# Mixture routing joined to its norm: logits interleaved with the turns, two lists merged by one maximum, shrinking search rounds

**Trace summary.** The page is one execution under the profiler, slowest core; times in us unless marked ns, Lnnn a source line. Parts: engine busy times, 40 slices in busy tenths (PEclk is TensorE's granted clock), DMA queues, the critical chain, the costliest instruction groups (busy, mean ns, idle before and its releaser), DMA issues. The chain is left out here.

```text
span 4420.8 us, 75366 instructions
## 1 busy us (share of the span) xinstructions
PE 3863.7 (87%) x26574; PEld 3348.4 (76%) x26574; DVE 2670.7 (60%) x5892; ACT 1496.7 (34%) x4491; POOL 1028.2 (23%) x1686
## 2 busy tenths in 40 slices
PE   6999999996678999998799999987768599997675
PEld 5888888885546999997499999966545389996454
DVE  6777777775876555555755555583463355555632
ACT  3444444443544222222522222243212244443122
POOL 1111111110011333332033333302027500000175
PEclk9999999997788999999899999988889799998898
DMA  1000000000010100001100000000349600002497
GB/s 61 9 10 9 10 9 10 10 2 29 29 41 20 34 33 33 33 33 28 49 20 30 33 33 33 33 29 10 117 114 257 169 1 1 1 1 78 122 250 179
DMA packets 148588, 221.89 MB, mean 50 GB/s; under 512 B 26025, under 2 KB 102505, under 8 KB 147578
## 3 DMA queue, kind: packets, MB, share of 16 engines
q1 hardware_dynamic: 123194, 174.72, 12.5%
q0 software_dynamic: 25152, 44.06, 4.9%
HBM read 182.22 MB, written 36.50 MB: 49 GB/s over the span
## 5 line engine op out<-in xcount | busy, mean ns | idle before, releaser
L1594 PE MATMUL ssm_pBC<-ssm_x_inner_high,ssm_w_bc_high 128*128 128x256 f32 x2304 | 701.2, 304 | 8.7 <-DVE ssm_w_bc_low L1759 8.7
L1594 PE MATMUL ssm_pBC<-ssm_x_inner_low,ssm_w_bc_high 128*128 128x256 f32 x2304 | 643.0, 279 | 0.0
L1594 PE MATMUL ssm_pBC<-ssm_x_inner_high,ssm_w_bc_low 128*128 128x256 f32 x2304 | 641.6, 278 | 0.0
L1594 PEld LDWEIGHTS ssm_pBC<-ssm_x_inner_high,ssm_w_bc_high 128*128 128x128 f32 x2304 | 436.5, 189 | 11.5 <-issue 8.9
L1594 PEld LDWEIGHTS ssm_pBC<-ssm_x_inner_low,ssm_w_bc_high 128*128 128x128 f32 x2304 | 437.4, 190 | 2.4
L1594 PEld LDWEIGHTS ssm_pBC<-ssm_x_inner_high,ssm_w_bc_low 128*128 128x128 f32 x2304 | 435.8, 189 | 0.0
L2396 POOL DMA_INDIRECT x_rows<-moe_exp_out,moe_token_of_slot x128 | 203.1, 1587 | 74.3 <-issue 35.2
L874 POOL TENSOR_TENSOR attn_a_oss_eps<-attn_a_oss,attn_a_eps_o 128x4 f32<-128x4 f32 x64 | 13.4, 209 | 877.0 <-ACT attn_a_on L779 877.0
L2387 POOL DMA_INDIRECT moe_exp_xe<-xn_rows,moe_token_of_slot x128 | 133.4, 1042 | 266.4 <-issue 148.4
L313 POOL TENSOR_TENSOR ssm_carrier<-all_ones 128x1 f32<-128x1 f32 x96 | 43.0, 448 | 637.1 <-PE ssm_pG L1617 637.1
L1742 ACT ACTIVATE ssm_BC<-ssm_pBC,ssm_bc_bias_now 128x256 f32<-128x256 f32 x96 | 45.5, 474 | 422.3 <-PE ssm_pBC L1594 422.3
(11 more groups left out here) (522 smaller groups left out, 12197.4 us busy)
## 6 DMA issues: line engine op xcount, KB each, us to landing
moe_w<-in_w13T SPq DMA_DIRECT2D x128, 352.0 KB, 4.1
ssm_w_bc<-in_xw_bc SPq DMA_DIRECT2D x78, 512.0 KB, 5.5
moe_w<-in_w2T SPq DMA_DIRECT2D x128, 192.0 KB, 4.9
attn_a_w_stage<-in_w_qkvg SPq DMA_DIRECT2D x56, 128.0 KB, 2.1
xn_rows<-moe_first_xn SPq DMA_DIRECT2D x2, 2560.0 KB
x_rows<-moe_route_zero_rows SPq DMA_DIRECT2D x2, 2176.0 KB, 8.7
x_rows<-all_x SPq DMA_DIRECT2D x2, 2048.0 KB, 8.6
all_x<-x_rows SPq DMA_DIRECT2D x8, 512.0 KB, 4.9
```

Of the source, the lines that this page charges most:

```text
L1594: last = mm(pBC[q][:, h, :], ws[w_part][:, k, h, :], xm[x_part][:, k, ds((m % HB) * SEQ, SEQ)], start=(k + h + w_part + x_part == 0), stop ...
```

**Timings so far.**

| stretch | first mixture layer | second |
|---|---|---|
| first turn of the norm to last logit | 3147.7 to 3169.6 | 4044.2 to 4067.0 |
| last logit to first round | 3169.7 to 3182.0 | 4067.0 to 4079.4 |
| 16 rounds of 1024 columns beside the shared expert | 3182.0 to 3252.2 | 4079.4 to 4149.9 |
| 16 rounds of 256 columns, VectorE busy in the 18 us about them | 15.10 us | 14.79 us |

**Task.**

```python
def _L1_ffn_ref(x, gate_w, w1, w2, w3, sw1, sw2, sw3):   # 64 experts, TOPK 6, CAPACITY 128
    ...
    logits = xf @ gate_w.T
    scores = jax.nn.softmax(logits, axis=-1)
    gate_vals, idx = jax.lax.top_k(scores, TOPK)
    ...
    fe = idx.reshape(-1)
    ft = jnp.repeat(jnp.arange(N), TOPK)
    onehot = (fe[:, None] == jnp.arange(E)[None, :]).astype(jnp.int32)
    pos = jnp.take_along_axis(jnp.cumsum(onehot, axis=0) - 1, fe[:, None], axis=1)[:, 0]
    keep = pos < CAPACITY
    buf = jnp.full((E, CAPACITY), N, dtype=jnp.int32)
    buf = buf.at[fe, pos].set(ft.astype(jnp.int32), mode='drop')
    ...
    xe = xpad[buf]
    h = jax.nn.silu(jnp.einsum('ecd,eid->eci', xe, w1)) * jnp.einsum('ecd,eid->eci', xe, w3)
    ye = jnp.einsum('eci,edi->ecd', h, w2)
    ...
    z = jax.nn.silu(xf @ sw1.T) * (xf @ sw3.T) @ sw2.T
    return (routed + z).reshape(Bb, Tt, D)
```

**Patch.** The norm and the route become one program: `norm_block` takes a `then`, whose parts each engine runs after its part of the norm. The turns use four PSUM banks of the shared expert. TensorE computes the logits of tile t - 3 right after the turns of tile t. VectorE takes `scores(0)` ahead of `softmax_max(1)`. Round n of the search leaves out the first 8n columns. The 16 rounds over both lists are replaced by one elementwise maximum of the first list with the second reversed. The steps of the shared expert are spread over the 30 gaps by a proportion.

```diff
-def norm_block(nc, g, layer, ..., load=None, make=None):
+def norm_block(nc, g, layer, ..., load=None, make=None, then=None):
...
-    ring = 4
+    ring, behind = 4, 3
...
-        ps = [s.ps(f"ps{i}", [P, KD, P]) for i in range(ring)]
+        ps = [s.ps(f"ps{i}", [P, KD, P]) for i in range(ring)] if then is None else then.turns
...
             @block.tensor
             def _(pe):
-                for t in range(TILES):
-                    pe.wait_ge(xr_ready, t + 1)
-                    wait(pe, stored, (t - ring + 1) * KD)
-                    for k in range(KD):
-                        last = nc.tensor.transpose(ps[t % ring][:, k, :], normed(t)[:, k * P:(k + 1) * P], g.ident[:])
-                    last.then_inc(turned, 1)
+                for t in range(TILES if then is None else TILES + behind):
+                    if t < TILES:
+                        pe.wait_ge(xr_ready, t + 1)
+                        wait(pe, stored, (t - ring + 1) * KD)
+                        for k in range(KD):
+                            last = nc.tensor.transpose(ps[t % ring][:, k, :], normed(t)[:, k * P:(k + 1) * P], g.ident[:])
+                        last.then_inc(turned, 1)
+                    if then and t >= behind:
+                        pe.wait_ge(stored, (t - behind + 1) * KD)
+                        then.logits(pe, t - behind)
+                if then:
+                    then.tensor(pe)
...
             def _(act):
...
                 act.wait_ge(stored, TILES * KD)
+                if then:
+                    then.scalar(act)
...
-            norm_block(nc, g, layer, keep=xn[:, :, 0:D])
-            route_block(nc, g, a, f"{layer}_route", xn, xn_rows, x_rows, idx, weights)
+            route = route_parts(nc, g, a, f, xn, xn_rows, x_rows, idx, weights)
+            norm_block(nc, g, layer, keep=xn[:, :, 0:D], then=route)
...
+    def logits(pe, t):
+        r, u = divmod(t, U)
+        wait(pe, loaded, 0 if t else 16)
+        for k in range(KD):
+            last = nc.tensor.matmul(R[r][:, u * NE:(u + 1) * NE], g.xT[:, k, t * P:(t + 1) * P], gwT[:, k, :],
+                                    start=(k == 0), stop=(k == KD - 1))
+        if u == U - 1:
+            last.then_inc(logits_out, 1)
...
         def beside():
             asked[0] += 1
-            if asked[0] % 16 and done[0] < beside_steps:
+            while done[0] * 30 < beside_steps * asked[0]:
                 shared_step(done[0])
                 done[0] += 1
...
-                        largest = V.max(top8, values[n % 2][:, 0:width])
+                largest = V.max(top8, values[n % 2][:, n * 8:width])
...
-                        n_left = st.mark(V.match_replace(values[(n + 1) % 2][:, 0:width], top8, values[n % 2][:, 0:width], 0.0))
+                n_left = st.mark(V.match_replace(values[(n + 1) % 2][:, n * 8:width], top8, values[n % 2][:, n * 8:width], 0.0))
...
         softmax_max(0)
-                softmax_max(1)
         scores(0)
+        softmax_max(1)
         choose(0)
...
         descend(val, U * P, found, found_ready)
         dve.wait_ge(found_ready, 1)
-                st.mark(V.tensor_copy(both[0][:, 0:CAP], found[0:NE, :]))
         dve.wait_ge(moved, 1)
-                st.done(V.tensor_copy(both[0][:, CAP:2 * CAP], R[0][0:NE, 0:CAP]))
-                descend(both, 2 * CAP, merged, merged_ready)
+        V.tensor_tensor(merged[:], found[0:NE, :], R[0][0:NE, 0:CAP][:, ::-1], ALU.max).then_inc(merged_ready, 1)
```

More of the change, by code:

```diff
@@ L116, with __init__ @@
 class SharedParts:
-    def __init__(self, sync, gate_up, project, tanh, hidden, add, y_added, rounds, tiles, chunks):
+    def __init__(self, sync, gate_up, project, tanh, hidden, add, y_added, turns, rounds, tiles, chunks):
         self.sync, self.gate_up, self.project, self.tanh = sync, gate_up, project, tanh
         self.hidden, self.add, self.y_added = hidden, add, y_added
-        self.rounds, self.tiles, self.chunks = rounds, tiles, chunks
+        self.turns, self.rounds, self.tiles, self.chunks = turns, rounds, tiles, chunks
+class RouteParts:
+    def __init__(self, turns, sync, gpsimd, logits, tensor, scalar, vector):
+        self.turns, self.sync, self.gpsimd, self.logits = turns, sync, gpsimd, logits
+        self.tensor, self.scalar, self.vector = tensor, scalar, vector
 class Shared:
@@ L169, with norm_block @@
 NT = TILES // 2
-def norm_block(nc, g, layer, second=None, scale=None, bias=None, residual=False, keep=None, load=None, make=None):
+def norm_block(nc, g, layer, second=None, scale=None, bias=None, residual=False, keep=None, load=None, make=None, then=None):
     halves = range(2)
-    ring = 4
+    ring, behind = 4, 3
     POOL_TILES = 6
@@ L197, in _ @@
                     load(sp)
+                if then:
+                    then.sync(sp)
             @block.vector
@@ L244, in _ @@
                     dve.wait_ge(added_late, TILES - POOL_TILES)
+                if then:
+                    then.vector(dve)
             @block.gpsimd
@@ L277, in _ @@
                     pool.wait_ge(added, POOL_TILES)
+                if then:
+                    then.gpsimd(pool)
             @block.tensor
             def _(pe):
-                for t in range(TILES):
-                    pe.wait_ge(xr_ready, t + 1)
-                    wait(pe, stored, (t - ring + 1) * KD)
-                    for k in range(KD):
-                        last = nc.tensor.transpose(ps[t % ring][:, k, :], normed(t)[:, k * P:(k + 1) * P], g.ident[:])
-                    last.then_inc(turned, 1)
+                for t in range(TILES if then is None else TILES + behind):
[8 more added lines that the diff above has]
+                        then.logits(pe, t - behind)
+                if then:
+                    then.tensor(pe)
             @block.scalar
@@ L2075, in load, with route_parts @@
         self.nc.sync.dma_start(self.w2[i][:].rearrange("p k n -> p (k n)"), self.a["w2T"][e]).then_inc(self.loaded[i], 16)
-def route_block(nc, g, a, layer, xn, xn_rows, x_rows, idx, weights):
+def route_parts(nc, g, a, s, xn, xn_rows, x_rows, idx, weights):
     U = TILES // 2
     two = range(2)
[L2083 to L2183, removed]
-                V = nc.vector
-                def softmax_max(r):
-                    dve.wait_ge(logits_out, r + 1)
-                    V.tensor_reduce(nm[:, r * U:(r + 1) * U], R[r][:].rearrange("p (u e) -> p u e", e=NE), AX.X, ALU.max,
-                                    negate=True).then_inc(max_ready, 1)
-                def scores(r):
-                    c = slice(r * U, (r + 1) * U)
-                    dve.wait_ge(exp_ready, r + 1)
-                    st.done(V.reciprocal(rs[:, c], sm[:, c]))
-                    st.done(V.tensor_tensor(sc[:, :, r, :], e[:, :, r, :], rs[:, c].unsqueeze(2).to_broadcast([P, U, NE]), ALU.mult))
-                    V.tensor_copy(xn[:, c, D:D + NE], sc[:, :, r, :]).then_inc(scores_ready, 1)
-                def choose(r):
-                    for u in range(U):
-                        st.mark(V.max(top[:, r * U + u, :], sc[:, u, r, :]))
-                    st.wait(st.n)
-                    st.done(V.memset(top[:, r * U:(r + 1) * U, TOPK:8], 2.0))
-                    for u in range(U):
-                        st.mark(V.match_replace(left[:, u, r, :], top[:, r * U + u, :], sc[:, u, r, :], -1.0))
-                    st.wait(st.n)
-                steps_each = shared.tiles + shared.chunks
-                beside_steps = shared.chunks + steps_each * (shared.rounds - 1) + shared.tiles
-                asked, done = [0], [0]
-                def shared_step(i):
-                    if i < shared.chunks:
-                        shared.hidden(dve, 0, i)
-                        return
-                    c, q = divmod(i - shared.chunks, steps_each)
-                    if c == shared.rounds - 1:
-                        shared.add(dve, c, q)
-                    elif q % 2 == 0:
-                        shared.add(dve, c, q // 2)
-                    else:
-                        shared.hidden(dve, c + 1, q // 2)
-                def beside():
-                    asked[0] += 1
-                    if asked[0] % 16 and done[0] < beside_steps:
-                        shared_step(done[0])
-                        done[0] += 1
-                def descend(values, width, out, ready):
-                    for n in range(CAP // 8):
-                        top8 = out[:, n * 8:(n + 1) * 8]
-                        largest = V.max(top8, values[n % 2][:, 0:width])
-                        if n == CAP // 8 - 1:
-                            largest.then_inc(ready, 1)
-                            return
-                        n_max = st.mark(largest)
-                        beside()
-                        st.wait(n_max)
-                        n_left = st.mark(V.match_replace(values[(n + 1) % 2][:, 0:width], top8, values[n % 2][:, 0:width], 0.0))
-                        beside()
-                        st.wait(n_left)
```

(187 more changed lines are left out.)

**Effect.** The kernel now needs 0.88% less time.

The changed kernel takes 4389.89 us (median of four, 4381.25 to 4392.81); the kernel before, timed beside it, takes 4427.47 us. The ratio is 0.9912 with a 95% interval of 0.9895 to 0.9929: 37.6 us less.

The account below looks back on a forecast made before the run. The prediction took the single chain of engines from the norm to the gather indices, in two routing stretches, as the bound: 29.8 + 8 + 2.4 = 40 us less, so 4386 us, range 4374 to 4397.

Parts of the forecast that it names:

- the three terms: On the two routing stretches: merge 29.8 us, head 8 us, narrower search rounds 2.4 us less, each for two layers.
- the largest term: Merge: one maximum of about 0.28 us replaces the second list's copy and sixteen rounds; 14.9 us per layer, 29.8 for two.
- The head, forecast at 8 us for both layers: Turns and logits: interleaved they need at least 18.7 us instead of 21.9; 4 us less per layer, 8 for two.
- unless the clock changes: Condition on turns and logits: interleaved, the same work needs at least 5.68 + 13.01 = 18.7 us unless TensorE's clock changes.
- The search, forecast 1.2 us shorter per layer: Search rounds: fewer columns would save 2.0 us per layer, partly only lengthening waits; counted 1.2 us, 2.4 for two.
- The way to the other side: Search: clock left at half after interleaved turns and logits, some 47 us more per layer, about 4480 us; slower: chance 0.02.

**Why the prediction was right, and which of its terms were mis-sized.**

The forecast was 4386 us with a range of 4374 to 4397; the kernel took 4389.89 us, 37.6 us less than before where 40 were forecast. By stretch, in the profiled pair, the three terms measured 29.9, 6.6 and -3.0 us, 33.5 together where 40.2 were forecast (that pair as a whole differs by 29.8, as its experts took 3.5 longer); the other 4 us of the 37.6 lie in how single executions differ, and no profile places them. So the largest term was right, and that the whole came so near is partly luck. Each mixture layer is read in four stretches: the head (from the norm's first statistics to the first MAX8 of the 1024-column search), the search beside the shared expert, the merge to the gather indices, and the experts.

- **The main cause.** The forecast's largest term said that the sixteen rounds over both lists lie bare on the chain of engines, and that one maximum in their place saves 14.9 us per layer. Measured: from the search's last MAX8 to the gather indices 16.76 us became 1.88 and 1.78 us, 29.9 us for both layers. With the maximum alone in the kernel before, the time fell by 28.2 us (4422.27 to 4394.06); with the rounds put back into the changed kernel, only 9.4 us of its gain were left (4412.90). The gain reaches the end because nothing else runs beside those rounds: in the 18 us about them TensorE was busy 0.8 us, ScalarE and GpSimd not at all, and the DMA share was 0.00.
- **No cost of the lists' new order was seen.** The second half's tokens now come reversed in the lists. The experts' stretch took 230.6 to 231.5 us with sorted lists in the changed kernel, and 228.9 to 234.4 us with unsorted ones over twelve layers of five kernels; with sorted lists in the kernel before 229.9 and 233.3 us. The 3.5 us by which it was longer in the profiled pair lie inside this spread.
- **The head, forecast at 8 us for both layers, came to 6.6 us, partly by luck.** The forecast took TensorE's work as 5.68 + 13.01 = 18.7 us, and as the gain the waiting between turns and logits, 3.2 us in one layer and 3.8 in the other, which it rounded up to 4 each. Turns and logits took 19.35 us, the stretch behind the last logit 12.1 us (12.4 before), and both heads together lost 6.6 us. But the 13.01 us were themselves a figure at a clock of 0.54, and the forecast's condition "unless the clock changes" turned out to be the largest unknown: the same interleaved code took 33.6 us or 39.5 us for the head, with the granted clock at full from 3.0 to 3.7 us after the first turn or at half throughout. The term came out near because the clock stayed at half in both profiled heads; at full clock in both, heads of 33.6 us would have made it some 18 us. Six of eight interleaved heads were at half, which could account for single times of the changed kernel 8 to 12 us apart (4381.25 beside 4389.53 to 4392.81); this is not shown, as only the execution of 4392.81 us, with both heads at half, has a profile.
- **The interleaving is not what made the head shorter.** With the logits after all turns, in the same joined program, four heads of four took 34.1 to 35.0 us, and the kernel 4374.49 us. So the joined program has this gain without the interleaving. Where it lies can be read: against the first head of the kernel before, the wait of 3.2 us ahead of the logits is gone and the logits take 7.26 us at full clock in place of 13.01 at 0.54, while the turns take 1.0 us more (6.72 in place of 5.68). So the clock weighs more than the wait that the forecast counted. Whether the missing barrier or the earlier load of the gate weights ended the wait was not tried apart. Running the logits three tiles behind the turns gave back some 5 us of this per layer whenever the clock stayed at half.
- **The search, forecast 1.2 us shorter per layer, became 1.5 us longer: the mis-sized term, with its sign wrong.** The forecast foresaw that narrower rounds partly only lengthen VectorE's waits for ScalarE's tanh. That half is right: with all 1024 columns everywhere the search from the fourth of the shared expert's twelve silus on is 1 us longer (43.13 + 11.28 us against 42.94 + 10.51), not the 2.0 us of the summed widths, and the kernel no slower than can be timed (ratio 0.9909 against 0.9912). What it missed is TensorE's clock at the search's beginning: it was 0.63 and then 0.81 where it had been 0.72 and then 1.00, and VectorE reached the shared expert's fourth silu after 18.26 us in place of 15.80. With matmuls of no use that filled TensorE's gaps ahead of the search, the clock stayed at 1.00 and 0.99 and the search took 67.55 and 68.45 us in place of 71.71 and 72.02. That the clock makes the slow beginning is shown; that the change causes it is not: five of six searches behind interleaved logits had it, one of four behind the head of the kernel before, and one of four with the logits after all turns in the joined program.
- **The way to the other side.** The forecast's strongest case for a slower kernel had the clock at half through the whole search, 47 us more per layer. The direction was seen, the size was not: the clock was back at 1.00 some 18 us into the search, and 2.46 us were lost.

The Trainium skill, "TensorE: Matmul & The Clock Gate", Part 1, section "What's actually happening", says that the clock is set by how busy TensorE has lately been, half when idle and full when kept busy. The search agrees: with the idle time of 4.04 us cut to 0.59 us the clock stayed at 1.00 instead of falling to 0.63. The head disagrees: TensorE was busy for all of the 19.4 us of turns and logits at 0.50, in six interleaved heads of eight, and the very same instructions rose to full clock in the other two. The measurement decides; what tells the two apart was not found.

**What to carry to other kernels.**

Two lists that are already in descending order need no second search: one elementwise maximum of the first with the reversed second gives the largest half as a set, and where the order inside the set is free, all the rounds on the bare chain go. Before narrowing an instruction in a loop with other engines, look for a wait behind it; here 1.9 us of shorter rounds per layer brought 1. A figure for TensorE's work that is read from a trace holds for the clock of that stretch: the 13.01 us of logits that the forecast took as work were 7.26 us at full clock. When TensorE's work is joined or interleaved, read the granted clock of the stretch in more than one execution, since the same code can run at either level.

**What was not expected of the hardware.**

- The same 97 turns and logits, interleaved, take 11.68 us at a mean granted clock of 0.87 and 19.37 us at 0.50, in two layers of one execution. Busy all the time, TensorE stayed at 0.50 for the 19.35 us of turns and logits. With the 32 turns first, with short waits for VectorE between them, and the 64 logits behind them, it rose 3.0 to 5.5 us after the first turn in four of four cases (mean 0.89 and 0.80 in the timed run).
- In the kernel before, the turns alone ran at a mean of 0.73 and 0.65 in the two layers, and after waits of 3.2 and 3.8 us the logits ran at 0.54 and 0.55, in 13.01 and 12.85 us; with the maximum alone added it was 0.62 and 0.75, and 0.50 twice behind the wait. The 64 logits took 7.26 us where the clock was full. So the turns raised the clock in eight heads of eight in which they came first and alone, and it fell again in the four in which a wait came behind them.
- MAX8 over 128 x 1024 takes 1.22 us and over 128 x 904 1.10 us, about 1 ns per column, and MATCH_REPLACE8 the same; a list of 256 columns takes 0.42 and 0.40 us.
